# A layer stack's first attention: scores as three products of high and low parts, and the odd units' steps in another order

### What is the reference?

```python
x = x + attn_a(layernorm(x))      # 16 heads of 64, 8 batches of 256 tokens, width 128, bias by distance
x = x + ffn(layernorm(x))         # router picks one of 8 experts for each token
x = x + attn_b(layernorm(x))      # causal over each 256 tokens, low-rank keys and values
x = x + ffn(layernorm(x))

# attn_a, the part that the change touches
qkv = x @ w_qkv.T                                   # (8, 256, 3072) -> q, k, v of 16 heads
scores = einsum('bhid,bhjd->bhij', q, k) * scale + bias
attn = softmax(scores)
out = einsum('bhij,bhjd->bhid', attn, v)            # then @ w_out.T
```

### Which lines change?

In the first attention (st == 0) queries and keys are no longer kept as one fp32 tile. ScalarE writes a high part (fp32r), VectorE then writes the low part, the difference of PSUM and the high part (fp32r), and the scores are the sum of high*high, low*high and high*low. The next QK waits for both. From step 5 on, the transposes TR(s-4) of an odd step stand ahead of QK(s) instead of behind it, on TensorE and ScalarE; VectorE makes the odd unit's low part behind its TR. The odd unit's scores stand behind the two PV instead of ahead of them. The second attention keeps its fp32 scores.

```diff
+    low_parts = ExitStack()
+    qk_low = at_first(low_parts, *(sb(f"qkl{i}", [128, 512], F32R, scope=low_parts) for i in range(2)))
...
+    high_parts = ExitStack()
+    qk_high = at_first(high_parts, *(sb(f"qkh{i}", [128, 512], F32R, scope=high_parts) for i in range(2)))
...
@@ TensorE: QK
             if U0 + u:
                 pe.wait_ge(a_t, U0 + u)
+                pe.wait_ge(v_t, min(U0 + u, NU))
...
+        def S_three(u):
+
+            high, low_ = qk_high[u % 2], qk_low[u % 2]
+            pe.wait_ge(a_t, u + 1)
+            pe.wait_ge(v_t, u + 1)
+            for hh, bank in enumerate(((1, 2), (3, 7))[u % 2]):
+                claim(bank, v_mn, 2 * u + hh + 1)
+            for it in range(2):
+                q, k_ = slice(128 * it, 128 * it + 128), slice(256, 512)
+                for n, (a, b) in enumerate(((high, high), (low_, high), (high, low_))):
+                    for hh in range(2):
+                        rows = slice(64 * hh, 64 * hh + 64)
+                        i = pe.matmul(PS[u % 2][hh][:, 256 * it:256 * it + 256], a[rows, q], b[rows, k_],
+                                      start=(n == 0), stop=(n == 2))
+            i.then_inc(t_s, 1)
+
         def S(u):
+            if st == 0:
+                S_three(u)
+                return
...
@@ TensorE: step
+            late = st == 0 and s % 2 and 5 <= s < NU
+            if late:
+                TR(s - 4)
             if 0 <= s < NU:
                 QK(s)
...
-            if 4 <= s < NU + 4:
+            if 4 <= s < NU + 4 and not late:
                 TR(s - 4)
...
             if s % 2 and 1 <= s < NU:
                 S(s - 1)
-                S(s)
+                if not late:
+                    S(s)
             if s % 2 and 5 <= s < NU + 4:
                 PV(s - 5)
                 PV(s - 4)
+            if late:
+                S(s)
...
@@ ScalarE: T
-            act.copy(a_qk[(U0 + u) % 2][:, :], PT_[:, :]).then_inc(a_t, 1)
+            if st == 0:
+                act_high(qk_high[u % 2][:, :], PT_[:, :], a_t)
+            else:
+                act.copy(a_qk[(U0 + u) % 2][:, :], PT_[:, :]).then_inc(a_t, 1)
...
@@ VectorE: a new T
+        def T(u):
+
+            if u >= 2:
+                dve.wait_ge(t_s, u - 1)
+            low(qk_low[u % 2][:, :], PT_[:, :], qk_high[u % 2][:, :], a_t, u + 1, v_t)
...
@@ VectorE: step, ahead of keep and TR
+            if st == 0 and 0 <= s < NU and (s % 2 == 0 or s < 5):
+                T(s)
             if s % 2 == 0 and 6 <= s < NU:
                 keep(s - 6)
...
@@ VectorE: step, behind TR
             if 4 <= s < NU + 4 and s not in (NU, NU + 1):
                 TR(s - 4)
+            if st == 0 and 5 <= s < NU and s % 2:
+                T(s)
```

More of the change, by code:

```diff
@@ L207, in build, with at_first @@
     f_tok = sb("f_tok", [128, NF], U32)
+    def at_first(scope, *made):
+        scope.close()
+        return made
+    low_parts = ExitStack()
+    qk_low = at_first(low_parts, *(sb(f"qkl{i}", [128, 512], F32R, scope=low_parts) for i in range(2)))
     f_xt = [sb(f"f_xt{i}", [128, 512]) for i in range(2)]
@@ L215, in build @@
     f_sub = sb("f_sub", [128, 4, NE])
-    def at_first(scope, *made):
-        scope.close()
-        return made
     base = ExitStack()
@@ L278, in build @@
     v_m, v_wv, v_wo, v_kd = (sem(n) for n in ("v_m", "v_wv", "v_wo", "v_kd"))
+    v_t = sem("v_t")
     v_x, v_l, v_mn, v_rs, v_nrm, v_pt1, v_o = (
```

### What did one profiled run look like?

The page is one execution under the profiler, slowest core; times in us unless marked ns, Lnnn a source line. Parts: engine busy times, 40 slices in busy tenths (PEclk is TensorE's granted clock), DMA queues, the critical chain, the costliest instruction groups (busy, mean ns, idle before and its releaser), DMA issues. The chain is left out here.

```text
span 669.1 us, 17786 instructions
## 1 busy us (share of the span) xinstructions
PE 646.4 (97%) x5406; PEld 546.0 (82%) x5406; DVE 478.1 (71%) x2147; ACT 533.9 (80%) x1776; POOL 354.1 (53%) x669
## 2 busy tenths in 40 slices
PE   6999999999999999999998999999999999999997
PEld 5778887888888788879996788888888878878997
DVE  4866767776786767988654767687768767898834
ACT  3997888788897889775764989898989898986664
POOL 4654545475546654732125545464756575572646
PEclk9999999999999999999998999999999999999999
DMA  8999899999940000035511000000000000013140
GB/s 264 303 331 321 224 312 326 322 326 305 283 117 17 17 1 1 33 97 166 143 48 50 10 1 1 3 1 10 17 14 5 14 29 2 2 35 102 47 129 18
DMA packets 86844, 74.48 MB, mean 111 GB/s; under 512 B 8001, under 2 KB 83399, under 8 KB 86496
## 3 DMA queue, kind: packets, MB, share of 16 engines
q1 hardware_dynamic: 82288, 66.24, 34.1%
q0 software_dynamic: 2848, 6.33, 2.9%
q10 hardware_dynamic: 1616, 0.79, 0.5%
HBM read 19.93 MB, written 54.00 MB: 110 GB/s over the span
## 5 line engine op out<-in xcount | busy, mean ns | idle before, releaser
L352 POOL TENSOR_SCALAR ring<-ring,rs 128x256 f32<-128x256 f32 (+1 forms) x500 | 218.2, 453 | 214.1 <-DVE rs L1249 213.6
L941 ACT ACTIVATE ring<-ring,mn 128x256 f32<-128x256 f32 (+1 forms) x512 | 243.2, 487 | 1.6 <-DVE mn L1238 1.6
L487 PE MATMUL ps<-ident,ring 128*128 128x128 f32 x896 | 120.8, 274 | 4.2 <-POOL ring L352 3.6
L598 PE MATMUL ps<-qk 64*128 64x256 f32 (+1 forms) x1024 | 115.2, 363 | 0.8 <-DVE mn L1238 0.6
L635 PE MATMUL ps<-pt,v 128*64 128x256 f32 (+1 forms) x1024 | 111.4, 359 | 0.2
L487 PEld LDWEIGHTS ps<-ident,ring 128*128 128x128 f32 x896 | 102.0, 143 | 10.6 <-POOL ring L352 5.2
L941 ACT ACTIVATION_READ_ACCUMULATOR ring<-ring,mn 128x1 f32 x512 | 103.6, 202 | 0.0
L635 PEld LDWEIGHTS ps<-pt,v 128*64 128x64 f32 x1024 | 65.5, 136 | 44.3 <-issue 13.7
L598 PEld LDWEIGHTS ps<-qk 64*128 64x128 f32 x1024 | 82.6, 186 | 18.8 <-issue 10.0
L909 ACT COPY qk<-ps 128x512 f32<-128x512 f32 x128 | 74.9, 585 | 24.9 <-PE ps L484 23.4
L1238 DVE CUSTOM_DVE_ANT_0 ring<-ps,cm 128x128 f32<-128x128 f32 (+1 forms) x256 | 73.8, 350 | 3.7 <-PE ps L598 3.7
(11 more groups left out here) (212 smaller groups left out, 1333.8 us busy)
## 6 DMA issues: line engine op xcount, KB each, us to landing
xs_scratch<-f_ys SPq DMA_DIRECT2D x16, 2064.0 KB, 20.0
yr_scratch<-f_ys SPq DMA_DIRECT2D x8, 1024.0 KB, 9.8
f_xs<-xs_scratch SPq DMA_DIRECT2D x50, 129.0 KB, 2.3
w<-in_W SPq DMA_DIRECT2D x16, 256.0 KB, 5.9
xs_scratch<-f_ys SPq DMA_DIRECT2D x2, 1677.0 KB, 20.1
yr_scratch<-f_ys SPq DMA_DIRECT2D x25, 64.0 KB, 1.6
T<-in_bias SPq DMA_DIRECT2D x2, 512.0 KB, 8.2
T<-in_bias SPq DMA_DIRECT2D x1, 1024.0 KB, 10.6
```

What stands on the lines that cost most here:

```text
L352: i = pool.tensor_scalar(ring[:, hh, it, 0:w], ring[:, hh, it, 0:w], rs[:, q], 1.0, ALU.mult, ALU.mult)
L487: return pe.transpose(out, src, ident[:, :])
L598: i = pe.matmul(PS[u % 2][hh][:, 256 * it:256 * it + w], qk[rows, 128 * it:128 * it + 128], qk[rows, 256:256 + w], start=True, stop=True)
L941: i = act.activation(ring[:, hh, it, 0:w], ring[:, hh, it, 0:w], ACT.Exp, bias=mn[:, q], scale=-1.0, accum_out=sm[:, q])
```

### What were the times without the change?

| | |
|---|---|
| time, median of 3 | 671.81 us (670.85 to 672.6) |
| the profiled execution's own time | 670.38 us |
| its span in the trace | 669.1 us |
| granted TensorE clock, mean | 0.997 |
| PE busy | 646.4 us, 97% |
| PE weight loads busy | 546.0 us, 82% |
| ACT busy | 533.9 us, 80% |
| DVE busy | 478.1 us, 71% |
| POOL busy | 354.1 us, 53% |

### Did it help?

The edit cost 6.2% of the run time.

| | before | after |
|---|---|---|
| time, median | 672.19 us | 713.82 us |
| profiled execution's own span | 669.1 us | 710.8 us |

The ratio is 1.0615, with a 95% interval of 1.0595 to 1.0635: slower by 41.6 us.

A forecast was written before the change was run, and what follows sets the result against it. TensorE was taken to bound the first attention. About 22 pairs without output product give +22 us, eight with one -4, uncounted overlap takes perhaps 5 back: +13 us, 685 us, range 665 to 700; slower 0.70.

The forecast's parts named there:

- the sum around the wait: First attention, pair without output product: 0.75 us spare - 2.7 + 0.4, a wait of 1.5, against 0.5 saved: +1.0 us.
- the pairs with an output product: First attention, eight pairs: the output product fills TensorE's gap, so the shorter products' saving stays, -4 us.
- the other pairs: First attention, about 22 pairs without output product: +1.0 us each, +22 us.
- new products that save 0.5 us in each: TensorE scores: 24 shorter instructions in 1.4 us per pair against sixteen in 1.93, 16 us over 32 pairs.
- work that it had not counted: Overlap of the wait with small TensorE work, perhaps 5 us back.
- The chain: Odd scores, VectorE's pass, unit o-2's reciprocal, GpSimd's 1.84 us scaling, then o-2's transposes on TensorE, with 0.75 us to spare.
- The wait: TensorE ahead of the odd transposes, for GpSimd's scaling: 1.5 us per pair without an output product.
- The other price: TensorE's score products: if the row halves do not overlap, far slower, near 705 us.
- the extra VectorE work: A subtraction like the 669 ns one per unit, 1.3 us per pair, taken to lie beside the chain.
- The other side: GpSimd chain hides behind small work and drift; shorter scores give nearly all their 16 us, 657 us; faster had chance 0.23.
- 0.75 us to spare: First attention today: slack between the end of GpSimd's scaling (156.11) and unit o-2's transposes (156.86).
- 2.7 us taken out: TensorE work between odd scores and the waiting transposes: 4.9 us today, only about 2.2 us after the change.

### Why was the prediction right in its direction and wrong in its size?

The prediction said 685 us, range 665 to 700; the kernel takes 713.8 us against 672.2. The main cause of the 41.6 us is the new order of TensorE's work, not the new products: with the order alone, the fp32 scores and no new VectorE work, the kernel took 703.3 us, +32.3 us. What failed is the sum around the wait that it foresaw: it put the start of the attention at nothing (it cost 5.4 us), the pairs with an output product at -4 us in all (they cost 3.6), the other pairs at +1.0 us each (measured 1.4), counting on new products that save 0.5 us in each (they save 0.13), and took 5 us back for work that it had not counted (nothing came back).

- **The chain was foreseen, and it is what costs.** The prediction held that the odd unit's scores, put behind the values' products, push back VectorE's pass over them, the older unit's reciprocal behind it, GpSimd's scaling and so the odd transposes, which at the same time stand earlier on TensorE. In the trace the pass starts at 167.92 us, the reciprocal at 169.31, the scaling runs from 169.57 to 171.41, the transposes start at 171.47. The wait was forecast at 1.5 us for each pair without an output product; the starts of the two groups of transposes lie 1.8, 2.1 and 2.6 us apart in the three such pairs of a batch, less 0.84 us of work: 0.9 to 1.7 us. This step was right, and near in size. Putting only the reciprocal ahead of the pass, in the kernel with the order alone, brought 703.3 us down to 692.9 and TensorE's wait for GpSimd from 25.7 to 6.0 us.
- **The reciprocal could not slip past the pass.** The Trainium skill, "TensorE: Matmul & The Clock Gate", section "Architectural detail: the array is 16× 32×32, not 1× 128×128", says that ScalarE and VectorE are strict FIFO. The trace agrees: ScalarE had finished the reciprocal's sums at 167.82 us, and the reciprocal stayed behind the pass until 169.31.
- **Both halves of the order cost.** Late odd scores alone: 686.5 us, +15.3. Early transposes on top of them: another 17 us (703.3). The products with their subtractions on top of both: another 9 us (713.8, +41.6), of which the traces put nearly 6 at the start and 2.4 in the pairs with an output product; the other pairs lose as much with the order alone (+1.39 us each) as with everything (+1.37). The early transposes also brought something that the prediction did not have: two groups of transposes side by side use the same PSUM banks, and the second waits until ScalarE and VectorE have emptied them, 0.55 us in a pair once GpSimd's wait was out of the way (in the kernel with the order alone and the reciprocal first). For the same reason the gain of moving the reciprocal was only 5 us (707.6 us) in the changed kernel itself, where VectorE reaches its copy behind a 0.68 us subtraction more: the waits for that copy rose from 4.8 to 12.5 us as those for GpSimd fell from 28.3 to 6.5.
- **Mis-sized: what the products save.** The prediction took 1.4 us for the pair's 24 instructions against 1.93, a saving of 0.5 us in each of 32 pairs, 16 us. The price of an instruction was right (two of them, one on each half of the rows, start every 0.117 us). But 0.22 us pass from a group's first pair to its second, and 0.21 us from its last to the group behind it: the two units together took 1.62 us side by side, and 0.90 us each, 1.80 us in all, once the new order had put the values' products between them. The saving is 0.13 us in a pair, some 4 us in all. The other price that it named, halves of the rows that do not overlap and a time near 705 us, did not come up: they overlap, and 713.8 us came about in another way.
- **Wrong: the extra VectorE work lies beside the chain.** With the products alone, in the old order, the kernel took 691.5 us, +20.4 us, although TensorE has less to do. 9.5 us of it arise at the start, where the scores of unit 1 wait 2.9 us for a low part that stands behind three subtractions for the weights, and where the clock was lower for longer. In the changed kernel that start costs 5.4 us (first values' product at 35.0 us instead of 29.6), 2.9 of them idle, the rest mostly at a granted clock of 0.73 and 0.59. The prediction looked at the steady state alone. Once inside, with the products alone, TensorE was busy 95.5 of 100 us instead of all of them: 2.3 us went ahead of scores, where VectorE made the odd unit's low part only behind the routing work of the layer behind, 1.2 us ahead of output products and 1.0 us ahead of transposes of normalised rows.
- **Wrong: the pairs with an output product gain 0.5 us.** They went from 11.14 to 11.61 us. Before the output product TensorE now waits 0.37 us for VectorE's low part of the last result, which stands behind the new subtraction. With the order alone such a pair took 11.3 us, with the products alone 11.7.
- **Wrong: 5 us back from small work.** Nothing came back. Worked out again with what the traces have, the 21 pairs without output product in the first seven batches cost 28.9 us more (1.37 each), the seven with one 3.6, the start 5.4, and the last pairs 3.2 (9.69 us instead of 7.49, 5.60 instead of 4.49): 41.1 us. The forecast had 22 for the first, -4 for the second, nothing for the third and -5 for the rest.
- **The other side** that the prediction named, the chain hidden and the shorter scores giving their 16 us, came up in no run: no kernel with any part of the change was under 686 us.

### What carries over to other kernels?

Before a group is moved on the bounding engine, count that engine's own work between what the group releases and what comes back to it, and set the chain through the other engines beside it; here 0.75 us to spare could not pay for 2.7 us taken out. When the longest wait is taken away, ask which one stood behind it: the two copies out of the same PSUM banks took half or more of the gain. A new step in front of the first units has a price of its own at the start, where every engine is still busy with the weights. And a new wait for an engine is also a wait for all that stands ahead in that engine's program: a subtraction of 0.7 us held TensorE for 1.0 us where routing work stood in front of it.

### What did the runs show of the hardware?

- Products on 64 rows, alternating between the two halves of the rows, run as pairs: two of 64x256 fp32r every 0.117 us, the time of one 128x256 product on all rows. The Trainium skill, "TensorE: Matmul & The Clock Gate", section "The mechanism", has weight loads and products on different row groups overlap; the trace agrees.
- A group of such products is slower at both of its ends: 0.22 us from its first pair to the second (166.91 to 167.13), then 0.117, and 0.21 us from its last pair to the products on all rows behind it (167.60 to 167.81). Splitting one group of 24 into two of 12 took 1.80 us instead of 1.62.
- After 2.9 us without a product at the start, the granted clock read 0.73 and then 0.59 in two stretches of 5 us, and products of 0.28 us took 0.41 to 0.45. The same gap of 2.9 us was followed by 0.99 and 0.50 in the same two stretches with the products alone, and by 0.81 and 0.85 in the changed kernel with the reciprocal moved ahead, so this cost differs from one kernel to the next (one profile of each).
